# The last expert layer computed on rows scattered to their experts instead of on all rows

### Which function is being tuned?

```python
scores = jax.nn.sigmoid(h @ gate_w.T)
sc = scores + gate_bias
grp = sc.reshape(-1, 8, 4)
group_scores = jax.lax.top_k(grp, 2)[0].sum(-1)
gidx = jax.lax.top_k(group_scores, 4)[1]
...
tki = jax.lax.top_k(masked, 8)[1]
tkw = jnp.take_along_axis(scores, tki, axis=1)
tkw = tkw / (tkw.sum(-1, keepdims=True) + 1e-20) * 2.5
combine = (jax.nn.one_hot(tki, 32) * tkw[..., None]).sum(1)
g = jax.nn.silu(jnp.einsum('th,eih->tei', h, w_gate))
u = jnp.einsum('th,eih->tei', h, w_up)
routed = jnp.einsum('tei,ehi->th', g * u * combine[:, :, None], w_down)
shared = jax.nn.silu(h @ sh_gate.T) * (h @ sh_up.T) @ sh_down.T
return routed + shared
```

### What was edited?

The split into high and low parts, and the pass of every expert over every row, are taken out. `route_and_scatter` loads the weights of all 32 experts to SBUF (as float32, with gate and up interleaved), and for each chunk normalises, chooses, computes the shared experts in float32, and finds each row's place in the list of each expert that it chose. GpSimd then writes the row (256 values, its 32 weights and its own number: 292 words) to its eight places in DRAM, with one indirect DMA for each tile and choice: 192 of them, 128 rows each. Each expert's list is padded to whole tiles, at most 224 tiles in all; a table says which rows and which expert each tile has. Meanwhile two arrays of sums in DRAM are filled with zeros. `sparse_experts` loads tile after tile, reads the tile's expert number into a register of TensorE, turns the rows, multiplies by gate and up in float32, weighs, turns the hidden values, multiplies by down, and GpSimd adds the result to the rows' sums in DRAM with an adding indirect DMA. Tiles take turns between the two arrays, and each add waits for the last one into its array. `take_sums` loads both arrays and adds them to the rows.

The diff, cut to what acts here (the choosing of experts itself and the products of the shared experts are left out):

```diff
-def route_groups(nc, g):
...
-def moe_silu(nc, g, first, count, per):
...
+ME, MW, MCAP, MT = 32, D + 32 + 4, SEQ * NB + P, NC * NB * 8 + 32
+RING, YRING, NACC = 8, 4, 2
+def route_and_scatter(nc, g, s, t):
...
+        with nc.Block() as block:
+            @block.sync
+            def _(sp):
+                for dst, n in ((gw[:], "m2_gate"), (bias[:], "m2_bias"), (tri[:], "ts_tri"), (marks[:], "m2_marks")):
+                    sp.dma_start(dst, g.d[n]).then_inc(consts_loaded, 16)
+                sp.dma_start(pad[:], g.d["m2_pad"]).then_inc(consts_loaded, 16)
+                sp.dma_start(t.rows[:, :, D + ME:MW].bitcast(I32), g.d["m2_ids"]).then_inc(consts_loaded, 16)
+                sp.dma_start(ws[:], g.d["m2_w"][ME:ME + 2].rearrange("e p n -> p e n")).then_inc(consts_loaded, 16)
+                for k in range(4):
+                    sp.dma_start(t.w[:, 8 * k:8 * k + 8], g.d["m2_w"][8 * k:8 * k + 8].rearrange("e p n -> p e n")
+                                 ).then_inc(t.w_loaded, 16)
+                sp.wait_ge(zeroed, 1)
+                for k in range(NACC):
+                    acc = g.scr_acc[k]
+                    sp.dma_start(acc[0:SEQ * NB].rearrange("(m p f) n -> m p f n", p=P, f=4)[:].rearrange("m p f n -> p m (f n)"),
+                                 bc(zeros[:].unsqueeze(1), [P, SEQ * NB // P // 4, 1024])).then_inc(cleared, 16)
+                    sp.dma_start(acc[SEQ * NB:SEQ * NB + P], zeros[:, 0:D]).then_inc(cleared, 16)
+                sp.wait_ge(consts_loaded, 16 * 7)
+                sp.dma_start(g.scr_rows[ME * MCAP:ME * MCAP + P], pad[:]).then_inc(cleared, 16)
+                sp.wait_ge(pads_ready, 1)
+                for e in range(ME):
+                    at = sp.value_load(pad_row[0:1, e:e + 1], min_val=0, max_val=ME * MCAP)
+                    sp.dma_start(g.scr_rows[bass.ds(at, P)], pad[:]).then_inc(cleared, 16)
+                sp.wait_ge(cleared, 16 * (NPAD + 1 + ME))
...
+                rows_turned(0)
+                for c in range(NC):
+                    logits(c)
+                    if c + 1 < NC:
+                        rows_turned(c + 1)
+                    ranks(c)
+                    if c >= 1:
+                        shared(c - 1)
+                shared(NC - 1)
+                pe.wait_ge(sel_ready, NC + 1)
+                pe.matmul(ps[:, 5, 0:ME], tri[:, P:2 * P], seen[:], start=True, stop=True).then_inc(total_psum, 1)
+                pe.wait_ge(diag_ready, 1)
...
+            @block.gpsimd
+            def _(pool):
+                for c in range(NC):
+                    pool.wait_ge(placed, c + 1)
+                    for b in range(NB):
+                        for k in range(8):
+                            at = bass.IndirectOffsetOnAxis(pos[:, c * NB + b, k:k + 1], axis=0)
+                            pool.indirect_dma_start(g.scr_rows, at, t.rows[:, c * NB + b, :], None).then_inc(scattered, 16)
+                pool.wait_ge(scattered, 16 * 8 * NTT)
...
+                def norm(c):
+                    layernorm(dve, link, [g.h[:, c, b, :] for b in range(NB)], [t.rows[:, c * NB + b, 0:D] for b in range(NB)],
+                              stats, mv, rs, ltmp)
+                    dve.engine_nop().then_inc(nx_ready, 1)
+                def choose(c):
+                    dve.wait_ge(e_ready, c + 1)
+                    link(dve.tensor_scalar(score[:], score[:], 1.0, None, ALU.add))
...
+                    dve.tensor_tensor(t.rows[:, c * NB:(c + 1) * NB, D:D + ME], comb[:], bc(cnt[:].unsqueeze(2), [P, NB, ME]), ALU.mult)
+                    link(dve.tensor_reduce(csum[:], sel[:].rearrange("p b e -> p e b"), AX_X, ALU.add))
+                    dve.wait_ge(rank_psum, c + 1)
+                    link(dve.tensor_tensor(seen[:], seen[:], csum[:], ALU.add))
+                    link(dve.tensor_tensor(val[:], ps[:, 5, 0:ES].rearrange("p (b e) -> p b e", b=NB),
+                                           bc(e_cap.unsqueeze(1), [P, NB, ME]), ALU.add))
+                    link(dve.tensor_tensor(val[:], val[:], sel[:], ALU.mult))
+                    for b in range(NB):
+                        op = dve.max(posf[:, c % 2, b, :], val[:, b, :])
+                    link(op)
+                    dve.tensor_scalar(pos[:, c * NB:(c + 1) * NB, :], posf[:, c % 2], -1.0, None, ALU.add).then_inc(placed, 1)
...
+                norm(0)
+                for c in range(NC):
+                    if c + 1 < NC:
+                        norm(c + 1)
+                    choose(c)
+                    if c >= 1:
+                        shared(c - 1)
+                shared(NC - 1)
+                dve.engine_nop().then_inc(sel_ready, 1)
...
+def sparse_experts(nc, g, s, t):
...
+            @block.sync
+            def _(sp):
+                sp.dma_start(e_no[:], g.d["m2_marks"][:, ME:2 * ME]).then_inc(const_loaded, 16)
+                for i in range(MT):
+                    if i >= RING:
+                        k = i - RING
+                        sp.wait_ge(added[k % NACC], 16 * (k // NACC + 1))
+                    at = sp.value_load(t.row[0:1, i:i + 1], min_val=0, max_val=ME * MCAP)
+                    sp.dma_start(x[:, i % RING], g.scr_rows[bass.ds(at, P)]).then_inc(x_loaded[i % RING], 16)
+            @block.tensor
+            def _(pe):
+                expert = {}
+                def turn_x(i):
+                    pe.wait_ge(x_loaded[i % RING], 16 * (i // RING + 1))
+                    if i >= 2:
+                        pe.wait_ge(xT_ready, i - 1)
+                    for d in range(DC):
+                        mm = pe.transpose(ps[:, i % 2, d * P:(d + 1) * P], x[:, i % RING, d * P:(d + 1) * P], g.ident[:])
+                    mm.then_inc(xT_psum, 1)
+                def gate_up(i):
+                    if i == 0:
+                        pe.wait_ge(t.w_loaded, 16 * 4)
+                    expert[i % 4] = pe.value_load(t.expert_no[0:1, i:i + 1], min_val=0, max_val=ME - 1)
+                    pe.wait_ge(xT_ready, i + 1)
+                    if i >= 2:
+                        pe.wait_ge(hid_ready, i - 1)
+                    for d in range(DC):
+                        w = t.w[:, bass.ds(expert[i % 4], 1), 2 * d * P:(2 * d + 2) * P].rearrange("p o n -> p (o n)")
+                        mm = pe.matmul(ps[:, 2 + i % 2, 0:2 * P], xT[:, i % 3, d], w, start=(d == 0), stop=(d == DC - 1))
+                    mm.then_inc(gu_psum, 1)
+                def turn_hidden(i):
+                    pe.wait_ge(hid_ready, i + 1)
+                    if i >= 2:
+                        pe.wait_ge(hT_ready, i - 1)
+                    pe.transpose(ps[:, 4 + i % 2, 0:P], hid[:, i % 2], g.ident[:]).then_inc(hT_psum, 1)
+                def down(i):
+                    pe.wait_ge(hT_ready, i + 1)
+                    if i >= 2:
+                        pe.wait_ge(y_ready, i - 1)
+                    w = t.w[:, bass.ds(expert[i % 4], 1), 4 * P:6 * P].rearrange("p o n -> p (o n)")
+                    pe.matmul(ps[:, 6 + i % 2, 0:D], hT[:, i % 2], w, start=True, stop=True).then_inc(y_psum, 1)
+                turn_x(0)
+                for i in range(-1, MT + 1):
+                    if i + 2 < MT:
+                        turn_x(i + 2)
+                    if i + 1 < MT:
+                        gate_up(i + 1)
+                    if 0 <= i < MT:
+                        turn_hidden(i)
+                    if i >= 1:
+                        down(i - 1)
+            @block.scalar
+            def _(act):
+                def x_to_sbuf(i):
+                    act.wait_ge(xT_psum, i + 1)
+                    if i >= 3:
+                        act.wait_ge(gu_psum, i - 2)
+                    act.activation(xT[:, i % 3].rearrange("p d n -> p (d n)"), ps[:, i % 2, 0:D], ACT.Copy).then_inc(xT_ready, 1)
+                x_to_sbuf(0)
+                for i in range(-1, MT):
+                    if i + 2 < MT:
+                        x_to_sbuf(i + 2)
+                    if i + 1 < MT:
+                        act.wait_ge(gu_psum, i + 2)
+                        if i >= 1:
+                            act.wait_ge(hid_ready, i)
+                        act.activation(silu[:, (i + 1) % 2], ps[:, 2 + (i + 1) % 2, 0:P], ACT.Silu).then_inc(silu_ready, 1)
+                    if i >= 0:
+                        act.wait_ge(hT_psum, i + 1)
+                        if i >= 2:
+                            act.wait_ge(y_psum, i - 1)
+                        act.activation(hT[:, i % 2], ps[:, 4 + i % 2, 0:P], ACT.Copy).then_inc(hT_ready, 1)
+            @block.vector
+            def _(dve):
+                dve.wait_ge(const_loaded, 16)
+                def weight(i):
+                    dve.wait_ge(x_loaded[i % RING], 16 * (i // RING + 1))
+                    if i >= 3:
+                        dve.wait_ge(hid_ready, i - 2)
+                    dve.scalar_tensor_tensor(pick[:, i % 2], e_no[:], t.expert[:, i:i + 1], x[:, i % RING, D:D + ME],
```

(179 more changed lines are left out.)

274 lines of the change are left out of this document (89 added, 185 removed).

### Where does the old version spend its time?

One profiled execution on the slowest core, in us unless ns is written; L12 is line 12 of the kernel. 1 busy time (PEld: TensorE's weight loads), 2 busy tenths in 40 slices (PEclk: granted clock), 3 DMA queues, 4 the chain that ended last, 5 costly groups with the idle time before them and its releaser, 6 DMA issues. The chain is left out here.

```text
span 4335.0 us, 47233 instructions
## 1 busy us (share of the span) xinstructions
PE 2983.8 (69%) x16152; PEld 2415.9 (56%) x16152; DVE 2220.6 (51%) x5111; ACT 1044.4 (24%) x1839; POOL 782.5 (18%) x653
## 2 busy tenths in 40 slices
PE   0368888864599852999942333168862499999997
PEld 0356666652355441888841222157752488888886
DVE  8366666667566451011117777222224666666665
ACT  0112222213366510222211111022211133333332
POOL 0011111110000024000030000321133233333332
PEclk9975555557799965999976666589885799999999
DMA  5000000002644104444440000555441100000001
GB/s 229 10 30 0 0 0 0 0 11 58 85 57 57 19 0 158 150 170 170 170 165 25 7 7 7 198 184 189 169 172 37 40 16 16 15 16 15 16 19 37
DMA packets 159533, 295.20 MB, mean 68 GB/s; under 512 B 59548, under 2 KB 115176, under 8 KB 145560
## 3 DMA queue, kind: packets, MB, share of 16 engines
q1 hardware_dynamic: 148632, 261.80, 19.6%
q0 software_dynamic: 10752, 31.47, 2.1%
HBM read 219.52 MB, written 73.40 MB: 68 GB/s over the span
## 5 line engine op out<-in xcount | busy, mean ns | idle before, releaser
L1648 PE MATMUL banks<-l_x_high,ms_w_high 128*128 128x512 f32 x816 | 328.4, 402 | 80.6 <-PEq L64 63.7
L1703 POOL TENSOR_TENSOR ms_hid_low<-ms_hid,ms_hid_cut 128x512 fp32r<-128x512 f32 x204 | 273.9, 1343 | 555.6 <-DVE ms_hid_cut L91 555.6
L1744 DVE SCALAR_TENSOR_TENSOR h_res<-banks,ms_comb,h_res 128x256 f32<-128x256 f32 x816 | 336.2, 474 | 0.0
L1650 PE MATMUL banks<-l_x_low,ms_w_high 128*128 128x512 f32 x816 | 325.7, 399 | 0.0
L1649 PE MATMUL banks<-l_x_high,ms_w_low 128*128 128x512 f32 x816 | 325.2, 399 | 0.0
L1724 DVE TENSOR_TENSOR ms_hid<-ms_silu,banks 128x512 f32<-128x512 f32 x204 | 140.2, 687 | 307.8 <-ACT ms_silu L1685 264.2
L1053 DVE TENSOR_REDUCE ah_max<-banks 128x1 f32<-128x640 f32 (+4 forms) x224 | 208.0, 953 | 118.0 <-PE banks L942 117.6
L1995 PE MATMUL banks<-eg_xT,eg_w 128*128 128x256 f32 x1024 | 234.1, 388 | 6.8 <-DVE eg_xT L2028 3.5
L1648 PE MATMUL banks<-ms_w_high,ms_hid_high 128*128 128x256 f32 x816 | 231.9, 284 | 1.7 <-DVE h_res L1744 1.7
L1650 PE MATMUL banks<-ms_w_low,ms_hid_high 128*128 128x256 f32 x816 | 230.7, 283 | 0.0
L1649 PE MATMUL banks<-ms_w_high,ms_hid_low 128*128 128x256 f32 x816 | 230.7, 283 | 0.0
(11 more groups left out here) (493 smaller groups left out, 6149.6 us busy)
## 6 DMA issues: line engine op xcount, KB each, us to landing
ec_w<-in_m_w SPq DMA_DIRECT2D x36, 1282.0 KB, 6.2
eg_w<-in_m_w SPq DMA_DIRECT2D x36, 1028.0 KB, 5.3
eg_w<-in_m_w SPq DMA_DIRECT2D x36, 1024.0 KB, 7.3
scr_slots<-ssm_zeros SPq DMA_DIRECT2D x5, 4096.0 KB
ec_x<-scr_slots SPq DMA_DIRECT2D x40, 512.0 KB, 6.6
ms_w<-in_m_w SPq DMA_DIRECT2D x42, 384.0 KB, 3.1
eg_x<-scr_slots SPq DMA_DIRECT2D x40, 256.0 KB, 7.0
scr_qk<-ap_parts SPq DMA_DIRECT2D x72, 128.0 KB, 2.3
```

What stands on the lines that cost most here:

```text
L1648: pe.matmul(out, ah, bh, start=first, stop=False)
L1650: return pe.matmul(out, ah, bl, start=False, stop=last)
L1703: pool.tensor_tensor(hl[:, n % 3, :], hid[:, n % 2, :], hm[:, n % 2, :], ALU.subtract).then_inc(low_ready, 1)
L1744: dve.scalar_tensor_tensor(g.h[:, c, b, :], ps[:, 4 + k % 4, 0:D], cw[:, slot, c, b:b + 1], g.h[:, c, b, :], ALU.mult, ALU.add).then_inc(y ...
```

### How long did it take before?

| | |
|---|---|
| time, median of 3 runs | 4340.74 us (4336.62 to 4340.9) |
| the profiled execution: its time, its span | 4336.73 us, 4335.0 us |
| mean granted TensorE clock, share of full speed | 0.795 |
| busy over the span: TensorE | 2983.8 us, 69% |
| busy over the span: VectorE | 2220.6 us, 51% |
| busy over the span: ScalarE | 1044.4 us, 24% |
| busy over the span: GpSimd | 782.5 us, 18% |
| moved by DMA over the span | 295.20 MB, 68 GB/s |

### What happened to the run time?

Faster: a run takes 3.4% less time than it did.

The changed kernel takes 4192.62 us (median of 4 runs, 4188.09 to 4196.95) against 4340.82 us before (median with a fourth run): 0.9659 of it, 95% interval 0.9642 to 0.9676, or 148 us less. Its profiled execution has a span of 4186.1 us and a mean granted clock of 0.777.

What follows compares the result with a forecast made beforehand. The last stage was taken to lie wholly on the path: 300 us routing and scatter, 560 us experts and 45 us sums make 905 us against 1,030, about 125 us less, so 4,215 us, between 4,080 and 4,400.

Steps and rivals of the forecast that it cites:

- All of it lies on the path: Last stage, some 1,030 us: all of it was said to bound the time, so its replacement, 905 us, counts in full.
- Routing and scatter: Start of the new stage: 192 indirect DMAs keep GpSimd 240 us; with first chunk, padding, last landings and barrier 300 us.
- Choosing on VectorE: Routing part: VectorE's choosing repeated for each chunk, 35 to 40 us a chunk, about GpSimd's pace.
- TensorE's need: Expert loop: three float32 products of 0.39 us and three transposes of up to 0.25 us, 1.6 to 1.9 us a tile.
- The pace of a tile: Expert loop: 2.5 us a tile, so 224 tiles in 560 us; 2.0 us a tile would give 4,105 us.
- handoffs between five engines: Expert loop: these and the register read add to TensorE's order; 2.5 us a tile was taken.
- The allowance for the adds: Expert loop: landing 2.8 us after issue, two arrays allow 1.5 us a tile; landing a microsecond or two later, 2 to 2.4.
- Sums, fill and barriers: End of the new stage: loading and adding 6.3 MB of sums, with fill and barriers, 45 us.
- The other side: Expert loop: late adds (3.5 us a tile) or TensorE's lower clock make experts 785 us, time 4,440 us; slower given 0.19.

### Why was the prediction right, and where its steps were not?

The main cause. TensorE had to go through 816 expert-tiles (an expert on a tile of 128 rows; 34 experts, 24 tiles) at 1.10 us each: 904 us from its first product to the end of the stage in the profile before. After the change it has 224 tiles, and with the adds of the results left out it went through them in 1.62 us each, never idle: 363 us. A tile became dearer, as its rows and its hidden values are turned (0.33 us) and its float32 products take 1.30 us; the gain is the count alone. That is 541 us less, and most of it is given back. 170 us go to the part ahead of the products, which grew from 125 to 295 us: the scatter of rows, behind which the two shared experts (48 of the 816) are now computed. 193 us go to the adds: without them the loop with its last landing and barrier fell from 566 to 373 us and the whole time from 4192.6 to 3997.5 us. The last 33 us are the loop's first and last tile with the barrier (10 us) and the loading of the sums (23 us). 540.8 - 170.3 - 193.4 - 33.2 leaves 143.9 us for the stage, and with the 5 us by which it began earlier the 149 us between the two profiled executions (148 us between the medians). The price of an expert-tile is read from the two traces and the run without adds; the old loop was not run with fewer experts.

Point by point:

- "All of it lies on the path; the old stage against the new." Right: the stage went from 1,029 to 885 us, where 1,030 and 905 had been put down. Of the 23 us by which the gain was more than forecast, 13 are the loop, 5 the routing and scatter, and 5 the earlier start of the stage, which no step accounts for.
- Routing and scatter, 300 us. Right, and for the reason given: 295 us, of which GpSimd issues 192 scatters back to back for 247 us after a first chunk of 38 us. Issuing every scatter twice added 253 us to the time. Choosing on VectorE, put at 35 to 40 us a chunk, came to 34 us (from 3327.7 to 3495.4 us for five chunks after the first), against GpSimd's 41 us a chunk, and so hides behind it.
- TensorE's need, 1.6 to 1.9 us a tile, from products of 0.39 us and turns of up to 0.25 us. Right at its lower end: 1.62 us. By the starts of its instructions in the run without adds a product took 0.43 us, as each shows as two records of 0.38 us that overlap, and a turn 0.11 us; the two errors offset each other.
- The pace of a tile, 2.5 us. The size was right (2.44 us), its reason was not, and that it came out so close is luck. It was built from TensorE's time plus handoffs between five engines and a register read, with the adds allowing 2 to 2.4 us. The allowance for the adds is the step that held: an add lands 3.9 us after its issue began, a microsecond later than the 2.8 us it was built from, and that sets the pace. The handoffs put on top cost nothing: with the adds left out, the same handoffs and the same register read left TensorE no gap. The whole 0.82 us above TensorE's need is the adds and the waits for them: GpSimd takes 1.56 us, not 0.95, to issue one, and the next into the same array starts 4.7 us after it in the middle (4.35 us at the least). At 4.5 us, two arrays make it 2.25 us a tile. Loads of rows that wait for the add of 8 tiles earlier are a smaller part: with 16 tiles of rows the pace was 2.37 us. What is left above 2.25 us is adds with a longer round trip, for which no run gives the cause. Plain writes in place of adds ran at 1.93 us a tile.
- Sums, fill and barriers, 45 us. Right: 11 us to the first add, 10 us from the last add's issue to the first load of sums, 23 us of sums.
- The other side, an add so late that a tile takes 3.5 us, or a clock at the lower level. Neither came: 2.44 us, and a granted clock of 1.00 in the loop (2.4 GHz) with TensorE busy 79% of it.

The Trainium skill, in "DMA: Bandwidth & Descriptors", section "Rules for kernel authors", says why the waits cannot simply go: an adding DMA reads its destination and writes it later, a write that lands in between is lost, so the earlier DMA's semaphore is to be waited for. Every add here waits for the one before into its array, so no run here shows such a loss. More arrays and longer rings keep the wait and make it idle less.

Making the three rings longer together (four arrays, 16 tiles of rows, 8 of results) gave a pace of 1.865 us, which is GpSimd's 1.56 + 0.30 us, and a time of 4082 us. More arrays alone gave 4171 us, a longer ring of rows alone 4177 us: with one wait shortened, another held the loop. What the longer ring of results gave by itself was not run.

### What carries over to other kernels?

Computing only the rows that chose an expert is worth the count of tiles times the tile's price, less what it costs to move rows there and results back; price each indirect DMA on its issuing engine, since GpSimd's issue alone (192 times 1.28 us) was 247 of the 295 us ahead of the loop. Where a loop reads, computes and writes back through rings, one slow landing can hold every ring that waits for it. Here lengthening one gave 22 or 15 us and all together 110 us, so lengthen them together, or time the loop without the write-back first. Busy shares of an engine that waits between instructions overstate its need (1.92 us a tile by busy time, 1.62 us when it was never idle).

### What did the runs show of the hardware that was not expected?

- An indirect DMA of 128 rows that adds keeps GpSimd 1.56 us, one that writes 0.96 us, each with 0.30 us to the next. One add, followed in the timeline, has landed 3.9 us after its issue began. The medians from issue to landing are 3.8 us for the adds with 16 tiles of rows, 4.0 us with four arrays, and 2.9 us for the scatters of rows in the changed kernel, in this order:

```profile
scr_acc<-me_y,me_x POOLq DMA_INDIRECT x224, 3.8
scr_acc<-me_y,me_x POOLq DMA_INDIRECT x224, 4.0
scr_rows<-me_rows,rg_pos POOLq DMA_INDIRECT x192, 2.9
```

- The Trainium skill, in "DMA: Bandwidth & Descriptors", section "Anatomy of one DMA — SWDGE (gpsimd) path", gives a DMA issued by GpSimd a fixed cost of about 2.0 us beside the time of its bytes, most of it the receipt of the write, and calls the making of descriptors small. The time from the end of the issue to the landing agrees roughly here (3.9 - 1.56 = 2.3 us for an add, 2.9 - 0.96 = 1.9 us for a scatter). GpSimd's issue, 0.96 or 1.56 us, is not small here: it sets the pace of the scatter and of the loop with longer rings. How much of it is the making of descriptors, no run shows.
- Adding also keeps the DMA engines busy about three times as long as writing, by an estimate that takes the loads of rows as equal in all runs. The DMA share in the loop times the pace is 0.35 x 1.62 = 0.57 us a tile without write-back, 0.48 x 1.93 = 0.93 us with writes and 0.70 x 2.44 = 1.71 us with adds: 0.36 us for a plain write of a tile's results, 1.14 us for an add of them. At the pace of 1.865 us, with all rings longer, the share was 0.92, again 1.15 us for an add (0.92 x 1.865 - 0.57).
- Reading a tile's expert number into a register of TensorE, and addressing the weights by it, left no gap: TensorE was busy 340 of 340 us with it.
